# State updates shared with GpSimd in the second layer, and two PSUM banks per routed block in the expert stages

## What was changed

In the second layer GpSimd does the multiply of the odd states from 3 on (`decay_odd`), and VectorE takes three masks in place of two in the first eight quads (GpSimd one in place of two). VectorE multiplies the even states before it waits for the product in PSUM. The add of the odd state, which stood ahead of `part` and `mask` in a turn, stands behind them, and so does its place in the order in which banks are emptied.

In the experts, input blocks and output blocks have two banks each. `hot` is one comparison over 64 places per list entry in place of 16 over 128, `mark` is twice as wide, and `members` does 32 matmuls in place of 16. `members` stands ahead of all of `up(3)`; `turn_in(0)` and `turn_in(1)` stand ahead of the block loop; `block_down` stands ahead of `turn_out`; `add_shared` for the first half moves ahead of the blocks, and `weights_in(0)` ahead of `block_in(0)`.

```diff
 ROUTED_FROM = SH * WORDS
-ROUND_P = 1.5 * 2.0 ** 30
+ROUND_P, ROUND_SUB = 1.5 * 2.0 ** 30, 1.5 * 2.0 ** 29
 FARTHEST = 1.6e38
 N_LOADS = (20, 30)
-N_TABLES = 6
+N_TABLES = 7
 
...
 
-    return [1] if j == 0 else [2, 3] if j == 1 else [j + 2] if j + 2 < DENSE else []
+    return [j + 2] if j + 2 < DENSE else []
 
...
 
-    return (0, 1) if k < NC else (0, 1, 2, 3)
+    return (0, 1, 2) if k < NC else (0, 1, 2, 3)
 
...
     for k in range(QUADS):
-        order += adds(k + 1) + ([("giv", k)] if k < NC else [])
+        order += adds(k + 1)[:1] + ([("giv", k)] if k < NC else []) + adds(k + 1)[1:]
     return order
...
 ADD_V_AT = (1, 2, 3, 4)
-ADD_SHARED_AT = (5, 6, 7, 8)
+ADD_SHARED_AT = (None, None, 7, 8)
 NARROW_AT = 12
...
         up_banks = [psum[:, i * BANK:i * BANK + 2 * F] for i in (0, 3)]
-        out_bank, in_bank, row_bank = (psum[:, i * BANK:i * BANK + D] for i in (1, 2, 2))
+        out_banks, in_banks = ([psum[:, i * BANK:i * BANK + D] for i in pair] for pair in ((1, 5), (2, 4)))
+        row_bank = psum[:, 2 * BANK:2 * BANK + D]
         own_bank = psum[:, BANK:BANK + 4 * LISTED]
...
                     on.wait_ge(sem["marked"], n + 1)
-                    for i in range(LISTS):
-                        on.wait_ge(sem["router"], n_router(n, f"hot{i // NC}"))
-                        m = pe.matmul(list_bank, hot[:, i, :], mark[:, i, :], start=(i == 0), stop=(i == LISTS - 1),
-                                      skip_group_check=True)
+                    on.wait_ge(sem["router"], n_router(n, "hot"))
+                    for h in range(P // SUB):
+                        for i in range(LISTS):
+                            m = pe.matmul(list_bank[h * SUB:(h + 1) * SUB, :], hot[:, i, :],
+                                          mark[:, i, h * DENSE:(h + 1) * DENSE], start=(i == 0), stop=(i == LISTS - 1),
+                                          skip_group_check=True)
                     m.then_inc(sem["listed"], 1)
...
                     on.wait_ge(sem[f"gth{i % RING}"], 16 * n_given(n, i, i % RING))
-                    on.wait_ge(sem["blk_ht"], done + i)
+                    if i == 1:
+                        on.wait_ge(sem["x_sh"], NC // 2 * n + 1)
+                    if i >= 2:
+                        on.wait_ge(sem["blk_ht"], done + i - 1)
                     for k2 in range(KD):
-                        m = pe.transpose(in_bank[:, k2 * P:(k2 + 1) * P], gathered[:, i % RING, k2 * P:(k2 + 1) * P],
+                        m = pe.transpose(in_banks[i % 2][:, k2 * P:(k2 + 1) * P], gathered[:, i % RING, k2 * P:(k2 + 1) * P],
                                          ident[:, :])
...
                     on.wait_ge(sem["owned_s"], n + 1)
-                    if j >= 1:
-                        on.wait_ge(sem["blk_y"], done + j)
+                    if j == 1:
+                        on.wait_ge(sem["x_sh"], NC // 2 * n + 2)
+                    if j >= 2:
+                        on.wait_ge(sem["blk_y"], done + j - 1)
                     for dh in range(KD):
-                        m = pe.matmul(out_bank[:, dh * P:(dh + 1) * P], slot_w[:, dh * P:(dh + 1) * P], hid_b[:, j % 2, :],
+                        m = pe.matmul(out_banks[j % 2][:, dh * P:(dh + 1) * P], slot_w[:, dh * P:(dh + 1) * P], hid_b[:, j % 2, :],
                                       start=True, stop=True, skip_group_check=True)
...
                 up(2)
-                up(3, (0,))
                 members()
-                up(3, (1,))
+                up(3)
                 down(2)
                 own_biases()
+                turn_in(0)
+                down(3, (0, 1))
+                turn_in(1)
                 on.wait_ge(sem["router"], n_router(n, "at_s"))
...
                                               "a place in the sorted rows, capped at their end")
-                        if j == 0:
-                            turn_in(0)
-                            down(3, (0, 1))
                         block_up(j, at[j % GROUPED])
...
                         down(3, (2 + j,))
+                    if 1 <= j <= BLOCKS:
+                        block_down(j - 1)
                     if j >= SETTLED + 2:
                         turn_out(j - SETTLED - 2)
-                    if 1 <= j <= BLOCKS:
-                        block_down(j - 1)
 
...
                     on.wait_ge(sem["blk_dn"], BLOCKS * n + j + 1)
+                    if j:
+                        on.wait_ge(sem["blk_y"], BLOCKS * n + j)
                     for k2 in range(KD):
-                        m = act.activation(yT_e[:, k2, bass.ds(at, P)], chunk(out_bank, k2), ACT.Identity,
+                        m = act.activation(yT_e[:, k2, bass.ds(at, P)], chunk(out_banks[j % 2], k2), ACT.Identity,
                                            bias=owned[:, 2 + k2, j:j + 1])
...
                     after("slot")
-                    dve.tensor_scalar(G_["high"], G_["slot"], 0.5 - P / 2, ROUND_P, ALU.add, ALU.add).then_inc(
+                    dve.tensor_scalar(G_["high"], G_["slot"], 0.5 - SUB / 2, ROUND_SUB, ALU.add, ALU.add).then_inc(
                         sem["router"], 1)
                     after("high")
-                    dve.tensor_scalar(G_["base"], G_["high"], ROUND_P, None, ALU.subtract).then_inc(sem["router"], 1)
+                    dve.tensor_scalar(G_["base"], G_["high"], ROUND_SUB, None, ALU.subtract).then_inc(sem["router"], 1)
                     after("base")
                     on.wait_ge(sem["tables"], N_TABLES)
-                    dve.tensor_tensor(mark, spread(G_["base"], DENSE),
-                                      floors[:, 0:DENSE].unsqueeze(1).to_broadcast([P, LISTS, DENSE]),
+                    dve.tensor_tensor(mark, spread(G_["base"], P // SUB * DENSE),
+                                      halves[:, :].unsqueeze(1).to_broadcast([P, LISTS, P // SUB * DENSE]),
                                       ALU.is_equal).then_inc(sem["router"], 1)
...
                     after("row")
-                    for i in range(LISTS):
-                        m = dve.tensor_scalar(hot[:, i, :], column[:, :], G_["row"][:, i:i + 1], None, ALU.is_equal)
-                        if i % NC == NC - 1:
-                            m.then_inc(sem["router"], 1)
+                    dve.tensor_tensor(hot, spread(G_["row"], SUB), column[:, :].unsqueeze(1).to_broadcast([P, LISTS, SUB]),
+                                      ALU.is_equal).then_inc(sem["router"], 1)
 
...
                     on.wait_ge(sem["blk_t"], DENSE * n + i + 1)
-                    dve.tensor_copy(hT_e[:, :, i * P:(i + 1) * P], in_bank.rearrange("p (k t) -> p k t", k=KD)).then_inc(
+                    dve.tensor_copy(hT_e[:, :, i * P:(i + 1) * P], in_banks[i % 2].rearrange("p (k t) -> p k t", k=KD)).then_inc(
                         sem["blk_ht"], 1)
...
                     cs = slice(2 * q, 2 * q + 2)
+                    if q < 2:
+                        on.wait_ge(sem["x_sh"], NC // 2 * n + q + 1)
                     dve.tensor_tensor(x[:, cs, :], x[:, cs, :], v[:, cs, :], ALU.add).then_inc(sem["res"], 1)
...
                     cs = slice(2 * q, 2 * q + 2)
-                    on.wait_ge(sem["down"], len(STEPS) * (n + 1))
-                    on.wait_ge(sem["res"], NC // 2 * n + q + 1)
+                    on.wait_ge(sem["down"], len(STEPS) * n + (2 if q < 2 else len(STEPS)))
+                    if q >= 2:
+                        on.wait_ge(sem["res"], NC // 2 * n + q + 1)
                     dve.tensor_tensor(x[:, cs, :], psum[:, 4 * BANK + 2 * q * D:4 * BANK + (2 * q + 2) * D].rearrange(
...
                 skips()
+                add_shared(0)
                 on.wait_ge(sem["ln_v"], NC * (2 * n + 2))
...
                 after("at_w")
-                block_in(0)
                 for j in range(BLOCKS + 2):
-                    if j == 0:
-                        block_in(1)
                     if j < BLOCKS:
...
                         weights_in(j, at[j % GROUPED])
-                        block_hidden(j)
-                    if j >= 1:
+                        if j == 0:
+                            block_in(0)
+                            add_shared(1)
+                            block_in(1)
                         for i in turned_after(j):
                             block_in(i)
+                        block_hidden(j)
                     if j >= SETTLED + 2:
...
 
-                def state(n):
-
-                    unit = "add", n
+                def decay(n):
                     st, old = st_b[:, n % 4, :], st_b[:, (n - 1) % 4, :]
-                    on.wait_ge(sem["unit"], N_FILLED[unit])
-                    if n == 0:
-                        dve.tensor_copy(st, bank_of(unit)).then_inc(sem["dve_done"], 1)
-                        return
                     if n >= 4:
...
                                       ALU.mult).then_inc(sem["st_half"], 1)
-                    on.wait_ge(sem["st_half"], n)
+
+                def state(n):
+
```

(47 more changed lines are left out.)

## What the kernel has to compute

```python
x = x + attn_a(layernorm(x), ...)            # 32 heads of 64, state 128
x = x + ffn(layernorm(x), ...)               # experts: the first of two times
x = x + attn_b(layernorm(x), ...)            # second layer
x = x + ffn(layernorm(x), ...)               # experts again

# attn_b: 64 heads of 8, state 128; each token t:
state = state * dA_t[..., None, None] + jnp.einsum('bgcp,bgn->bgcpn', dtx_t, B_t)
y_t = jnp.einsum('bgn,bgcpn->bgcp', C_t, state)

# ffn: 16 routed experts of 256 -> 128 -> 256, two for each token, and 2 shared ones
aff = sigmoid(x @ wa);  topk_p, topk_i = top_k(aff, 2);  topk_p /= sum(topk_p)
expert(x) = (gelu(x @ g + gb) * (x @ w1 + b1)) @ w2 + b2
out = x + shared(x) + routed(x) weighted by topk_p
```

## The kernel as it stood

| what | value |
|---|---|
| median time | 962.42 us |
| the profiled execution | 960.08 us, span 958.8 us |
| PE busy | 874.7 us (91%) |
| DVE busy | 717.9 us (75%) |
| ACT busy | 596.8 us (62%) |
| POOL busy | 591.6 us (62%) |
| mean granted TensorE clock | 0.975 |
| 740 to 760 us (second layer, states): PE, DVE, ACT, POOL busy in 20 us | 15.90, 18.91, 7.64, 13.95 us |
| 600 to 620 us (routed blocks): the same | 17.75, 14.96, 10.19, 9.59 us |
| 600 to 620 us: DMA share | 0.94 |
| DVE in a turn of the states: multiply, add, take out giv, two masks | 0.83 or 1.23, 0.69, 0.68, 1.28 us |
| POOL in the same turn: product for the next states, two masks | 1.60, 3.35 us |
| first expert stage: the 16 `hot` comparisons (L2196) | 3.14 us |
| first expert stage: `mark` on DVE (L2190), its product on POOL (L2744) | 0.42, 0.62 us |

### Its profile

One profiled execution on the slowest core, in us unless ns is written; L12 is line 12 of the kernel. 1 busy time (PEld: TensorE's weight loads), 2 busy tenths in 40 slices (PEclk: granted clock), 3 DMA queues, 4 the chain that ended last, 5 costly groups with the idle time before them and its releaser, 6 DMA issues.

```text
span 958.8 us, 23193 instructions
## 1 busy us (share of the span) xinstructions
PE 874.7 (91%) x9330; PEld 733.2 (76%) x9330; DVE 717.9 (75%) x1287; ACT 596.8 (62%) x970; POOL 591.6 (62%) x603
## 2 busy tenths in 40 slices
PE   8799999999999999999999897898789788898992
PEld 7588888888888888888888876887666347676982
DVE  4787889888988998898889657754594967357744
ACT  4897778777787796777876351452587435241551
POOL 4895698779687987796887734433338741332342
PEclk9999999999999999999999999999899999899997
DMA  4222212121122112121110564954012112452744
GB/s 125 90 91 71 78 45 72 51 78 57 50 72 78 45 51 72 62 73 34 45 57 1 161 199 159 313 195 137 1 48 69 22 28 55 132 169 95 244 153 167
DMA packets 68417, 89.79 MB, mean 94 GB/s; under 512 B 11570, under 2 KB 49494, under 8 KB 68310
## 3 DMA queue, kind: packets, MB, share of 16 engines
q1 hardware_dynamic: 63062, 77.81, 25.3%
q0 software_dynamic: 3072, 8.39, 2.8%
q10 hardware_dynamic: 2176, 2.10, 0.7%
HBM read 59.57 MB, written 8.52 MB: 71 GB/s over the span
## 4 chain that ended last, share of the span: by engine, by line
PE 60%; DVE 19%; POOL 7%; ACT 6%; issue 5%; DMA 2%; another core or an unknown queue 0%; ACTq 0%; DVEq 0%; POOLq 0%; SPq 0%
PE psum L829 23%; PE psum L912 6%; PE psum L801 5%; PE psum L1129 5%; PE psum L904 5%; DVE arena L1951 3%; PE psum L957 3%; PE psum L1143 3%; DVE v L2385 2%; PE psum L1301 1%; DVE arena L1988 1%; POOL arena L2588 1%; PE psum L1267 1%; PE psum L1231 1%; DMA arena<-scratch_y 1%
## 5 line engine op out<-in xcount | busy, mean ns | idle before, releaser
L829 PE MATMUL psum<-vT,split 128*128 128x512 f32 x1368 | 343.5, 401 | 7.6 <-DVE arena L1951 6.5
L1951 DVE SCALAR_TENSOR_TENSOR arena<-psum,arena 128x1023 f32<-128x1023 f32 (+2 forms) x208 | 264.7, 1279 | 63.4 <-ACT arena L1458 42.1
L829 PEld LDWEIGHTS psum<-vT,split 128*128 128x128 f32 x1368 | 249.9, 189 | 62.1 <-DVE arena L1951 8.4
L1458 ACT ACTIVATE arena<-psum,arena 128x512 f32<-128x512 f32 x160 | 108.7, 691 | 51.6 <-PE psum L829 49.5
L2537 POOL TENSOR_TENSOR split<-arena,split 128x256 fp32r<-128x256 f32 x114 | 83.7, 743 | 29.6 <-ACT split L1385 29.6
L1475 ACT ACTIVATE arena<-arena 128x1024 f32<-128x1024 f32 x80 | 84.6, 1063 | 24.4 <-POOL arena L2564 24.3
L2564 POOL TENSOR_TENSOR arena<-arena,v 128x1021 f32<-128x1021 f32 x32 | 76.5, 2389 | 35.9 <-DVE arena L1951 35.9
L801 PE MATMUL psum<-ident,arena 128*128 128x128 f32 x568 | 71.3, 273 | 5.4 <-POOL arena L2594 4.3
L801 PEld LDWEIGHTS psum<-ident,arena 128*128 128x128 f32 x568 | 64.5, 140 | 13.7 <-POOL arena L2594 5.3
L1129 PE MATMUL psum<-arena,vT 128*128 x496 | 67.2, 279 | 1.9 <-DVE arena L2245 0.9
L1129 PEld LDWEIGHTS psum<-arena,vT 128*128 128x128 f32 x496 | 60.9, 193 | 4.9 <-issue 4.5
(11 more groups left out here) (283 smaller groups left out, 1739.0 us busy)
## 6 DMA issues: line engine op xcount, KB each, us to landing
bcast<-scratch_a SPq DMA_DIRECT2D x32, 512.0 KB, 4.3
vT<-arena SPq DMA_DIRECT2D x62, 256.0 KB
arena<-in_w_a SPq DMA_DIRECT2D x16, 768.0 KB, 4.3
arena<-in_wout_a SPq DMA_DIRECT2D x8, 256.0 KB, 2.8
scratch_v<-v SPq DMA_DIRECT2D x8, 256.0 KB, 5.1
arena<-scratch_y ACTq DMA_DIRECT2D x8, 256.0 KB, 5.1
arena<-scratch_y SPq DMA_DIRECT2D x8, 256.0 KB, 5.1
arena<-in_wg SPq DMA_DIRECT2D x4, 512.0 KB, 5.6
```

The costliest lines, as they stand in the source:

```text
L829: m = pe.matmul(bank, split[:, t % SPLITS, i, q, :], vT[:, j, q, half * BANK:(half + 1) * BANK], start=(n == 0), stop=(n == 3 * KD - 1))
L1458: act.activation(tile[:, hs], wide_of(t)[:, hs], ACT.Identity, scale=w[:, TAPS - 1:TAPS], bias=0.0).then_inc(sem["tap0"], 1)
L1951: dve.scalar_tensor_tensor(out=tile[:, s:T], in0=bank[:, 0:T - s], scalar=cw_a[:, j, i, TAPS - 1 - s:TAPS - s], in1=tile[:, s:T], op0=ALU. ...
```

## Expected

A ring of VectorE and TensorE was taken to pace the second layer where the change acts, with DMA busy 94% in the expert stages. Experts' gain and second layer's loss gave 962.4 - 5.5 + 2 = 959 us, range 951 to 966.

## Measured

The kernel now needs 1.4% more time.

The change makes the kernel slower: 974.4 us against 961.66 us, a ratio of 1.0136 (95% interval 1.011 to 1.0163). The 974.4 us is the median of four runs, of which one, at a mean granted TensorE clock of 0.741, took 1218.13 us; the ratio goes by the other three, 973.1, 973.43 and 975.38 us. The profiled execution took 973.43 us, span 972.2 us, 13.4 us more than the span before.

What follows compares the result with a forecast made beforehand.

Steps and rivals of the forecast that it cites:

- What was forecast for the experts: Both expert stages: two stages give 6 us, some of it lost to DMA, leaving a gain of 5.5 us.
- 2.5 us at the head: Start of an expert stage: blocks about 2 us from start to start, second block 1 us earlier; gain 2.5 us.
- 0.5 for the shorter comparison: Expert stage: comparison falls from 3.14 to about 1.1 us, partly spent on wider mark and twice the matmuls; gain 0.5 us.
- 0.3 at the tail: End of an expert stage: a gain of about 0.3 us.
- the 6 us that the sum took: Both expert stages together: gain of 6 us before the loss to DMA, busy 94% there.
- The ring of the second layer: Second layer, VectorE and TensorE: late odd add lengthens a turn from 5.88 to 6.2 us, 2 us lost over six turns.
- three masks 1.92: Second layer, within the 6.2 us turn: VectorE's three masks take 1.92 us, at 0.64 us each.
- The strongest way to the other side: Second layer: ring costs 1.2 us a turn as GpSimd's multiply delays its masks, earlier blocks only wait for rows; 968 us.

## Looking back

### Why the prediction was wrong

Forecast were 959 us, with a range of 951 to 966; measured were 974.4. The main cause: with the odd states' multiply on GpSimd and their add behind the masks, one event (the end of TensorE's product with the states) starts VectorE's three masks and GpSimd's three operations at once. They hold each other up, and the masks take 4.38 us a turn in place of 1.89. With GpSimd's three operations cut to 8 of 512 columns and everything else as changed, the kernel took 954.6 us in place of 974.4.

- What was forecast for the experts, 5.5 us over both stages, is what the experts' part measured alone: 955.92 against 961.47 us. That the totals agree is in part luck. The terms of a stage (2.5 us at the head, 0.5 for the shorter comparison, 0.3 at the tail) make 6.6 us over two stages and not the 6 us that the sum took, and they were not earned where they were forecast. Of the 2.5 us at the head, 1.5 were to come from the third block following the second after 2 us in place of 3.5; it did (1.99 us). The other 1 us, an earlier second block, did not come: the second block started 0.4 us later and the first 1.1 us later. The wider marks on GpSimd, started beside VectorE's comparison, took 2.10 us in place of 0.62, and TensorE then ran `up(3)` in 4.61 us, at a granted clock of 0.63, where a product of the same size took 2.76 us at full clock in the same kernel. In the middle of the stage nothing was forecast. But the third block started 1.1 us earlier and the last one 2.7 us earlier (651.02 against 653.70), so more than half of the first stage's 2.85 us came in the middle, where blocks followed each other after 1.34 us in places, not 1.6.
- The ring of the second layer was rightly drawn: the late odd add frees the bank of the third exponent, then the exponents, the state products, the product with the states, the taking out, the masks. The forecast was 6.2 us a turn; with GpSimd's operations cut to 8 columns it measured 6.00.
- The step that failed is the term "three masks 1.92". It priced a mask by a row in which two masks stood almost clear of GpSimd (1.28 us for the pair). In the changed kernel the three took 4.30 us on the chain, 2.5 us more than with GpSimd's operations cut short (1.80). A turn at full clock took 8.50 us with GpSimd's work and 6.00 without it: exactly that difference. The trace before had a hint that the prediction passed over: the multiply of the states, with both operands in SBUF, took 1.23 us in one place and 0.83 in another, beside running GpSimd operations, and with those cut short it takes 0.69.
- A second term was missing from the sum: the clock. With waits of over 3 us a turn on TensorE, its granted clock in the 40 us from 745 was 0.77, where it was 1.00 in the kernel before; the product with the states took 1.93 in place of 1.03 us, and turns on the ring took 9.46 to 10.91 us where the last took 8.50. Over the five turns from 739.13 to 788.68 the changed kernel needed 49.6 us, with GpSimd's operations cut short 31.7. Of the 17.8 us between them 5 x 2.5 = 12.5 are masks (five turns at full clock would be 42.5 and 30.0 us); the other 5.3 are the clock. By this estimate the masks alone would have missed the range: 959 + 12.5 = 971.5 us. That the clock fell because of the waits is read from the rows and not shown by a run of its own.
- The strongest way to the other side, 968 us, named the right operation, GpSimd's multiply, but another mechanism: it let the multiply delay GpSimd's own masks, at 1.2 us a turn. Held up were VectorE's masks, by 2.5 us a turn, and the half clock came on top.
- Neither half of the rearrangement is the whole cost. With the odd add put back early and the multiply left on GpSimd the kernel took 959.0 us (6.73 us a turn), with the multiply back on VectorE and the add left late 964.7 us. That is 3.1 and 8.8 us more than the old second layer with the new experts, 955.9 us; both together cost 17.5 to 18.5 us. The 3.1 us are no more than the spread of the runs allows, but the turns differ plainly: the old turn of 5.88 us was the shortest of those measured.

### What to carry to other kernels

Before work is moved between VectorE and GpSimd, ask which VectorE operations with two SBUF operands will then run beside a GpSimd operation, and do not price those by a row in which they ran alone: here a mask of 0.68 us took 1.15 to 1.76 us. Of two orders take the one in which GpSimd runs while VectorE reads PSUM or waits anyway. And when an operation that frees a PSUM bank is put behind others, add up the ring that it closes, and count long waits of TensorE in it twice: once as time, once as a lower clock for the products that follow. Here waits of over 3 us a turn went with a clock of 0.77, waits of 1.9 to 2.4 us with 0.89, waits of 1.1 to 1.2 us with 0.97 to 1.00.

### What the runs showed of the hardware

- Three VectorE multiplies with both operands in SBUF (0.68 us each when alone, 1.89 for the three, as they overlap a little) took 4.38 us when three GpSimd operations ran back to back beside them, 2.86 us when one ran beside them from start to end, and 2.40 us when only the last 0.64 us of one did. They did not block for the whole of GpSimd's 4.47 us: in order they took 1.15, 1.76 and 1.64 us and ended at about 760.96, 762.66 and 764.2, each 0.55 to 0.6 us after an operation of GpSimd had ended (760.41, 762.09, 763.64). The two engines took turns. With one operation beside them, too, the multiply that was held up ended 0.55 us after it (757.17 after 756.62, and 759.33 after 758.78), and the two multiplies behind it took 0.68 us each.
- VectorE's adds with one operand in PSUM took 0.68 to 0.70 us in the kernel before, in the changed one and in all four experiments.
- GpSimd pays too: its mask took 1.27 us clear of the masks of VectorE and 1.65 to 1.72 us beside them, its product for the next states 1.16 us where it started first and 1.59 us where it followed one of VectorE's masks.
- GpSimd's busy time says little of its price: it fell from 35.0 to 29.0 us in the stretch that grew by 21.9 us.
